# Clamped decay differences of a state-space layer: formed on ScalarE from broadcast fp32 rows instead of by bf16 products on TensorE

## The diff under test

The products over six rows, their operands `csl` and `csr` and the three-way bf16 split of the sums are gone. The sums are stored as fp32 rows in DRAM. For each unit four DMAs spread 512 sums of one head over all 128 partitions (`csb`, 256 KB each, one buffer for each half), and the same sums by token on the partitions (`cj`) are loaded once a group. ScalarE computes `relu(cj - csb)` with `cj` as the bias, 128 columns at a time as each chunk has its own bias column, from SBUF into the same PSUM buffers. ScalarE now waits for VectorE's reading of the buffer, where TensorE did.

```diff
 # sync engine
-            def load_cs(g, v):
+            def load_cs(g, v, half):
                 for head in range(2):
-                    r, h = head * HEADROWS, 2 * v + head
-                    src = cs_dram[g].rearrange("(s h) t -> h s t", h=HPG)[h]
-                    sp.dma_start(csl[r:r + SPLITS, v % 2], src).then_inc(cs_in[v % 2], 16)
-                    sp.dma_start(csr[r + SPLITS:r + CSK, v % 2], src).then_inc(cs_in[v % 2], 16)
+                    sp.dma_start(csb[:, half, head],
+                                 cs_dram[g, 2 * v + head, half * HALF:(half + 1) * HALF].unsqueeze(0)
+                                 .broadcast_to([P, HALF])).then_inc(cs_in[half], 16)
...
+                if not (last and v == UPG - 1):
+                    sp.wait_ge(relu.sem, relu.at(n, 1))
+                    load_cs(g if v < UPG - 1 else g + 1, (v + 1) % UPG, 0)
                 # ... the loads of eb
+                if not (last and v == UPG - 1):
+                    sp.wait_ge(relu.sem, relu.at(n, 3))
+                    load_cs(g if v < UPG - 1 else g + 1, (v + 1) % UPG, 1)
+                if v == 3 and not last:
+                    sp.dma_start(cj[:, (g + 1) % 2], hp_dram[g + 1, :, 3]).then_inc(cj_in, 16)
 # tensor engine
-                def broadcast(i):
-                    b, half = i % 2, i // 2
-                    if i == 0:
-                        pe.wait_ge(cs_in[v % 2], 16 * 4 * ((UPG // 2) * g + v // 2 + 1))
-                    if i >= 2:
-                        pe.wait_ge(glm.sem, glm.at(n, i - 2))
-                    elif not (first and v == 0):
-                        pe.wait_ge(glm.sem, glm.at(n - 1, i + 2))
-                    r = slice(i % 2 * HEADROWS, i % 2 * HEADROWS + CSK)
-                    for c in range(4):
-                        t = slice(half * HALF + c * P, half * HALF + (c + 1) * P)
-                        m = pe.matmul(pc[b][:, c * P:(c + 1) * P], csl[r, v % 2, t],
-                                      csr[r, v % 2, t], start=True, stop=True)
-                    m.then_inc(pc_full.sem, 1)
...
-                    broadcast(0)
-                    broadcast(1)
 # ... the x projection, what comes from the states, the transposes
-                broadcast(2)
-                broadcast(3)
 # scalar engine
                 def decay(i):
-                    b = i % 2
-                    act.wait_ge(pc_full.sem, pc_full.at(n, i))
-                    A(pc[b][:], pc[b][:], ACT.Relu, scale=-1.0).then_inc(relu.sem, 1)
+                    b, half = i % 2, i // 2
+                    if b == 0:
+                        act.wait_ge(cs_in[half], 32 * (n + 1))
+                    if i == 0 and v == 0:
+                        act.wait_ge(cj_in, 16 * (g + 1))
+                    if half:
+                        act.wait_ge(glm.sem, glm.at(n, i - 2))
+                    elif not (first and v == 0):
+                        act.wait_ge(glm.sem, glm.at(n - 1, i + 2))
+                    for c in range(4):
+                        m = A(pc[b][:, c * P:(c + 1) * P], csb[:, half, b, c * P:(c + 1) * P], ACT.Relu,
+                              bias=cj[:, g % 2, 4 * half + c, 2 * v + b:2 * v + b + 1], scale=-1.0)
+                    m.then_inc(relu.sem, 1)
                     act.wait_ge(relu.sem, relu.at(n, i))
                     A(pc[b][:], pc[b][:], ACT.Exp, scale=-1.0).then_inc(expd.sem, 1)
 # setup: one fp32 store of the sums where three bf16 stores stood
-                A(csp[:, 0], pb[:], ACT.Copy).then_inc(s_act, 1)
+                A(csf, pb[:], ACT.Copy).then_inc(s_act, 1)
...
-                A(csp[:, 1], res1, ACT.Copy).then_inc(s_act, 1)
-                A(csp[:, 2], res2, ACT.Copy).then_inc(s_act, 1)
...
-                chain(dve.tensor_tensor(res1, pb[:], csp[:, 0], ALU.subtract))
-                chain(dve.tensor_tensor(res2, res1, csp[:, 1], ALU.subtract))
+                chain(dve.tensor_copy(by_group(3), chunk_group_head(T[2])))
```

More of the change, by code:

```diff
@@ L40 @@
 SELK = SPLITS * HPG
-CSK = 2 * SPLITS
-HEADROWS = 32
 ROOT_STEPS = 10
@@ L141, in build @@
         ssq = sb("ssq", [P, L])
-        csl = sb("csl", [HEADROWS + CSK, 2, L], BF16)
-        csr = sb("csr", [HEADROWS + CSK, 2, L], BF16)
+        csb = sb("csb", [P, 2, 2, HALF])
+        cj = sb("cj", [P, 2, NCH, HPG])
         hp = sb("hp", [P, 3, NCH, HPG])
@@ L165, in build @@
         bcraw_in, bcpar_in = sem("bcraw_in"), sem("bcpar_in")
-        cs_in = [sem("cs0_in"), sem("cs1_in")]
+        cs_in, cj_in = [sem("cs0_in"), sem("cs1_in")], sem("cj_in")
         hp_in, hpc_in = sem("hp_in"), sem("hpc_in")
@@ L181, in build @@
         xs_f, xd_f = event("xs_f"), event("xd_f")
-        pc_full = event("pc_full", 4)
         relu = event("relu", 4)
@@ L224, in build @@
         SETUP_DVE_X, SETUP_DVE_ADT, SETUP_DVE_CS = 4, 21, 23
-        SETUP_DVE_DIFF, SETUP_DVE_R1, SETUP_DVE_R2, SETUP_DVE_HP = 24, 25, 26, 28
-        SETUP_ACT_W, SETUP_ACT_ABS, SETUP_ACT_A, SETUP_ACT_CS0, SETUP_ACT_CHUNK = 3, 4, 6, 7, 8
-        SETUP_ACT_R1, SETUP_ACT_CS, SETUP_ACT = 10, 11, 12
+        SETUP_DVE_DIFF, SETUP_DVE_HP = 24, 27
+        SETUP_ACT_W, SETUP_ACT_ABS, SETUP_ACT_A, SETUP_ACT_CS, SETUP_ACT_CHUNK, SETUP_ACT_T3 = (
+            3, 4, 6, 7, 8, 9)
+        SETUP_ACT = 10
         hid = hs[:].rearrange("p s k t -> p (s k t)").bitcast(F32).rearrange("p (c n) -> p c n", c=NCH)
@@ L270, in build @@
         T = [acc[:].rearrange("p c n -> p (c n)")[:, i * L:(i + 1) * L] for i in range(4)]
-        hpx = accg[:][:, 0:6].rearrange("p c n -> p (c n)").rearrange("p (g k c h) -> p g k c h", g=G, k=3,
+        hpx = accg[:].rearrange("p c n -> p (c n)").rearrange("p (g k c h) -> p g k c h", g=G, k=4,
                                                              c=NCH)
-        csp = ys[:, 0, 0:3, :]
+        csf = st[:].rearrange("p c n -> p (c n)")
         e127 = xsf[:, 0:P]
         dtb, alog = yt[:, 0:P], yt[:, P:2 * P]
-        res1, res2 = eb[:], ssq[:]
         def chunks(t):
@@ L363, in step @@
                             load_bc(0, 1)
[L364 to L367, removed]
+                    sp.wait_ge(s_act, SETUP_ACT_CS)
+                    sp.dma_start(cs_dram.rearrange("g h t -> (g h) t"), csf).then_inc(s_cs, 16)
                     sp.wait_ge(s_dve, SETUP_DVE_HP)
+                    sp.dma_start(cj[:, 0], hpx[:, 0, 3]).then_inc(cj_in, 16)
+                    sp.wait_ge(s_cs, 16)
+                    load_cs(0, 0, 0)
                     sp.dma_start(hp[:, 0:2], hpx[:, 0, 0:2]).then_inc(hp_in, 16)
[L370 to L373, removed]
+                    load_cs(0, 0, 1)
                     sp.wait_ge(s_act, SETUP_ACT)
                     sp.dma_start(ecs_dram.rearrange("g h t -> (g h) t"), sq[:]).then_inc(s_ecs, 16)
-                    load_cs(0, 1)
-                    sp.dma_start(hp_dram[:, :, 0:3].rearrange("g p k c h -> p g (k c h)"),
+                    sp.dma_start(hp[:, 2], hpx[:, 0, 2]).then_inc(hpc_in, 16)
+                    sp.dma_start(hp_dram.rearrange("g p k c h -> p g (k c h)"),
                                  hpx.rearrange("p g k c h -> p g (k c h)")).then_inc(s_hp, 16)
@@ L399, in step @@
                                  .broadcast_to([HD, L])).then_inc(eb_in.sem, 16)
[L400 to L406, removed]
+                if not (last and v == UPG - 1):
+                    sp.wait_ge(relu.sem, relu.at(n, 3))
+                    load_cs(g if v < UPG - 1 else g + 1, (v + 1) % UPG, 1)
+                if v == 3 and not last:
+                    if first:
+                        sp.wait_ge(s_hp, 16)
+                    sp.dma_start(cj[:, (g + 1) % 2], hp_dram[g + 1, :, 3]).then_inc(cj_in, 16)
                 if not (last and v >= UPG - 2):
@@ L556, in step @@
                 opening = first and v == 0
-                if not opening:
-                    broadcast(0)
-                    broadcast(1)
                 pe.wait_ge(wsplit.sem, wsplit.at(n))
@@ L734, in before @@
                 A(T[3], T[3], ACT.Exp).then_inc(s_act, 1)
-                act.wait_ge(s_dve, SETUP_DVE_R1)
-                A(csp[:, 1], res1, ACT.Copy).then_inc(s_act, 1)
-                act.wait_ge(s_dve, SETUP_DVE_R2)
-                A(csp[:, 2], res2, ACT.Copy).then_inc(s_act, 1)
                 A(sq[:], pb[:], ACT.Exp).then_inc(s_act, 1)
@@ L850, in step @@
                 if first and v == 1:
-                    act.wait_ge(s_cs, 16 * SPLITS)
+                    act.wait_ge(s_cs, 16)
                     act.wait_ge(s_ecs, 16)
+                    act.wait_ge(s_hp, 16)
                 if not (first and v == 0):
@@ L990, in before @@
                 assert made[0] == SETUP_DVE_DIFF
-                chain(dve.tensor_tensor(res1, pb[:], csp[:, 0], ALU.subtract))
-                assert made[0] == SETUP_DVE_R1
-                dve.wait_ge(s_act, SETUP_ACT_R1)
-                chain(dve.tensor_tensor(res2, res1, csp[:, 1], ALU.subtract))
-                assert made[0] == SETUP_DVE_R2
```

(8 more changed lines are left out.)

## The computation

```python
zxbcdt = hidden_states @ in_proj_w.T                 # gate, x, B, C, dt
dt = softplus(dt + dt_bias);  Adt = -exp(A_log) * dt
A_cumsum = cumsum(Adt within a chunk)
L = exp(segment_sum(Adt))      # exp(cs[i] - cs[j]) for i >= j, else 0
Gm = einsum('bcihn,bcjhn->bhcij', C, B)
Y_diag = einsum('bhcij,bcjhd->bcihd', Gm * L, xs)
states, Y_off = ...            # the part between chunks
y = (Y_diag + Y_off + D * x) * silu(gate)
y = grouped_rms_norm(y) * norm_w @ out_proj_w.T      # then norms and linear layer
```

## The kernel as it stood

| | before |
|---|---|
| median of three runs | 1744.95 us |
| time of the profiled execution | 1742.02 us |
| its span in the profile | 1740.2 us |
| TensorE busy | 1631.0 us (94%) |
| VectorE busy | 1477.0 us (85%) |
| ScalarE busy | 1121.4 us (64%) |
| GpSimd busy | 884.9 us (51%) |
| moved by DMA | 104.97 MB |
| granted TensorE clock, mean | 0.97 |

### Its profile

One profiled execution on the slowest core, in us unless ns is written; L12 is line 12 of the kernel. 1 busy time (PEld: TensorE's weight loads), 2 busy tenths in 40 slices (PEclk: granted clock), 3 DMA queues, 4 the chain that ended last, 5 costly groups with the idle time before them and its releaser, 6 DMA issues.

```text
span 1740.2 us, 27864 instructions
## 1 busy us (share of the span) xinstructions
PE 1631.0 (94%) x10944; PEld 964.0 (55%) x10944; DVE 1477.0 (85%) x2073; ACT 1121.4 (64%) x1584; POOL 884.9 (51%) x431
## 2 busy tenths in 40 slices
PE   4689999999999999999999999999999999999745
PEld 2255556555565556555665556555665566655422
DVE  5789988889888887888888888898888888898688
ACT  3467676667766676667766676667766676666233
POOL 2134444674456543673456643673356643773352
PEclk9899999999999999999999999999999999999877
DMA  3041222111221222112221222112211222121201
GB/s 111 23 136 50 63 66 70 56 55 52 73 63 38 63 66 70 56 47 61 74 62 38 63 66 70 56 45 63 73 56 44 63 66 59 57 61 38 91 1 49
DMA packets 51466, 104.97 MB, mean 60 GB/s; under 512 B 16264, under 2 KB 19976, under 8 KB 51336
## 3 DMA queue, kind: packets, MB, share of 16 engines
q1 hardware_dynamic: 51336, 103.19, 20.2%
HBM read 97.98 MB, written 4.98 MB: 59 GB/s over the span
## 4 chain that ended last, share of the span: by engine, by line
PE 78%; DVE 12%; ACT 4%; issue 4%; POOL 1%; POOLq 0%; ACTq 0%; DVEq 0%
PE pa L431 19%; PE pa L433 18%; PE pa L432 18%; PE pd L536 5%; PE pb L591 5%; PE pb L621 5%; PE pb L576 2%; DVE bcT L1004 2%; DVE st L1180 2%; PE pc L521 2%; DVE xT L1004 2%; DVE gl L1132 1%; PE pa L631 1%; PE pd L682 1%; PE pa L682 1%
## 5 line engine op out<-in xcount | busy, mean ns | idle before, releaser
L1004 DVE SCALAR_TENSOR_TENSOR xT<-xpad,par,xT 128x1024 f32<-128x1024 f32 x192 | 431.0, 2245 | 6.7 <-ACT xT L778 2.2
L431 PE MATMUL pa<-hs,ws 128*128 128x512 bf16 x1024 | 393.6, 384 | 11.2 <-ACT bcT L755 8.0
L432 PE MATMUL pa<-hs,ws 128*128 128x512 bf16 x1024 | 392.7, 383 | 0.0
L433 PE MATMUL pa<-hs,ws 128*128 128x512 bf16 x1024 | 392.6, 383 | 0.0
L1393 POOL TENSOR_TENSOR yt<-yt,eb 128x896 f32<-128x896 f32 x64 | 133.4, 2085 | 442.0 <-DVE eb L1054 442.0
L1398 POOL TENSOR_TENSOR ys<-yt,ys 128x1024 bf16<-128x1024 f32 x64 | 150.0, 2344 | 208.6 <-ACT ys L801 208.6
L431 PE MATMUL pa<-wo,ys 128*128 128x512 bf16 x512 | 197.6, 386 | 11.5 <-DVE sd L1077 4.0
L862 ACT ACTIVATE zT<-pa 128x512 f32<-128x512 f32 x128 | 75.9, 597 | 200.0 <-PE pa L433 199.9
L1132 DVE TENSOR_TENSOR gl<-pc,cbm 128x512 f32<-128x512 f32 x256 | 171.7, 682 | 36.3 <-ACT pc L821 36.1
L432 PE MATMUL pa<-wo,ys 128*128 128x512 bf16 x512 | 196.8, 384 | 0.0
L433 PE MATMUL pa<-wo,ys 128*128 128x512 bf16 x512 | 196.6, 384 | 0.0
(11 more groups left out here) (168 smaller groups left out, 2970.9 us busy)
## 6 DMA issues: line engine op xcount, KB each, us to landing
raw<-in_w_sets SPq DMA_DIRECT2D x65, 512.0 KB, 3.7
eb<-ecs_dram SPq DMA_DIRECT2D x128, 256.0 KB, 4.0
rawo<-in_wo_w SPq DMA_DIRECT2D x64, 256.0 KB, 3.5
bcraw<-in_bc_w SPq DMA_DIRECT2D x16, 256.0 KB, 2.8
accg<-in_hT SPq DMA_DIRECT2D x2, 1024.0 KB, 6.1
csl<-cs_dram SPq DMA_DIRECT2D x128, 6.0 KB
csr<-cs_dram SPq DMA_DIRECT2D x128, 6.0 KB
hs<-in_hidden SPq DMA_DIRECT2D x1, 2048.0 KB, 11.8
```

What stands on the lines that cost most here:

```text
L431: pe.matmul(out, lhi, rhi, start=start, stop=False)
L432: pe.matmul(out, lhi, rlo, start=False, stop=False)
L433: return pe.matmul(out, llo, rhi, start=False, stop=stop)
L1004: dve.scalar_tensor_tensor(dst, xpad[:, i:i + L], taps[:, i:i + 1], dst, ALU.mult, ALU.add).then_inc(ev_sem, 1)
```

## Measured

Run time stayed within half a per cent, down by 0.36%.

| | before | after |
|---|---|---|
| median of seven runs each | 1743.07 us | 1737.9 us |
| ratio, with its 95% interval | | 0.9964 [0.9954, 0.9973] |
| span in the profile | 1740.2 us | 1735.7 us |
| TensorE busy | 1631.0 us | 1589.9 us |
| VectorE busy | 1477.0 us | 1516.8 us |

The account below looks back on a forecast made before the run. The prediction took TensorE to bound the repeated stage: 1745 us, less 43.5 us for the removed products, plus 8 us given back, about 1709 us, with 8 in 10 between 1694 and 1735 us.

Parts of the forecast that it names:

- TensorE bounds the repeated stage: From 800 to 1000 us, TensorE was taken as the bound: busy 199.64 of 200 us, VectorE 171.91, ScalarE 135.12.
- its sixteen small products a unit: Removing these bf16 products from TensorE saves 0.68 us a unit, 43.5 us over 64 units, all on the path.
- A pass of 128 columns: ScalarE's Relu: 250 ns a pass, four 1.0 us where one took 0.59, 1.7 us more a unit.
- The added work on ScalarE fits in idle time: ScalarE would be busy about 149 of some 195 us; it waited 30.1 us for TensorE before the gate's Silu.
- 5 us to VectorE in two units of a group: Where the next group's B and C are convolved, VectorE releases TensorE: 0.3 us given back in each such unit.
- 3 us to banks that ScalarE frees late: Some 3 us of the gain given back to banks that ScalarE frees later.
- The strongest way to a slower kernel: 128-column activations cost 400 ns, ScalarE needs 4 us more a unit and becomes the bound, near 1775 us; slower 0.12.
- The added DMA of 1 MB a unit: Rows of sums add 1 MB a unit to a DMA share of 0.21, each half requested most of a unit ahead.

## Afterwards

### Why the forecast of 1709 us missed 1737.9 us

The main cause of the small gain is the Relu split into four passes a quarter. It takes 2.6 us a unit more of ScalarE, which runs the copy and the square of the gated y later. GpSimd's passes over them then lie more on VectorE's convolutions, whose instructions grow from 2245 to 2381 ns. VectorE's busy time goes from 1477 to 1517 us, and its share of the chain of waits from 12% to 48%, while TensorE's falls from 78% to 24%. With one Relu pass of 512 columns instead of four the kernel took 1712.3 us, 26 us less and 3 us from the forecast. With the four passes kept but GpSimd's two passes over y (its low part and the sum of its squares) cut to one column it took 1704.2 us. With one Relu and the two narrow passes it took 1701.9 us: the four passes cost 26 us beside GpSimd's full passes and 2 us beside narrow ones.

- TensorE bounds the repeated stage, and its sixteen small products a unit, 0.34 us for eight on the chain of waits, are worth 43.5 us: the bound was right for the kernel before, and the size is shown in part. TensorE's busy time fell by 41 us. The most that two kernels show is some 35 us: with GpSimd's two passes narrow in both, the kernel before took 1737.3 us and the one without the products, at one Relu a quarter, 1701.9 us. Where the other 8 us went stays open.
- A pass of 128 columns was estimated at 250 ns, four a quarter at 1.7 us more a unit: too small. The passes were 364 ns long and, overlapping, 309 ns apart; over the kernel the Relus took 316.5 us instead of 150.4, which is 2.6 us a unit. The estimate took the slope from longer passes, and these had no bias read from a column: one pass of 512 columns with such a bias, and with its source in SBUF, took 688 ns instead of 588. The Trainium skill, page ScalarE: Activation LUTs, section What ACT_TABLE_LOAD costs, states about 280 ns plus 0.833 ns a column with a bias from a column, and an overlap of about 93 ns between passes; by that an estimate is 387 ns, or 294 ns apart. The trace, with 364 and 309 ns, agrees within some 6%.
- The added work on ScalarE fits in idle time, so it costs nothing: the step that failed. ScalarE did have that time (158.42 of 200 us busy after), but it is not the sum of its idle time that counts, it is what waits behind the delayed passes. GpSimd waited 273.0 us for the copy of y after the change, 208.6 us before it, and 202.2 us with one Relu pass a quarter. In a unit of the first group the copy of y ran 2.35 us later and the three instructions of the convolution took 7.64 us instead of 6.31. Three such instructions on B and C with no GpSimd pass beside them took 3.9 us.
- The forecast gave back 8 us of the 43.5: 5 us to VectorE in two units of a group and 3 us to banks that ScalarE frees late. The gain fell short of 43.5 us by 38 us. VectorE was busy for 171.91 of 200 us before, some 21 us of a unit's 24.6, which left 3 us to a unit of TensorE that was to shrink by 0.7 us. With one Relu pass a quarter, where the convolutions stay at 2279 ns, this room was enough for 1712.3 us; at 2381 ns it was not. In the first and last group, where TensorE has less to do, the change lost 4.9 and 3.9 us.
- The strongest way to a slower kernel, ScalarE as the bound at 400 ns a pass, near 1775 us: at 364 ns the passes were nearly that long, but 309 ns apart, and ScalarE was 3% of the chain of waits after the change and VectorE 48%.
- The added DMA of 1 MB a unit is no cost: with the rows of sums spread over 8 partitions instead of 128, and 62 MB less traffic, the kernel took 1735.7 us, the same within the intervals.

No run separates how much of the 26 us is collision and how much is VectorE's waits for ScalarE. The profiles of the two kernels with one and with four passes speak for the collisions: VectorE is busy for 1488.7 and 1516.8 us, 28 us more, and idle for 221.1 and 218.9 us, nearly the same, although its waits for ScalarE and GpSimd together grow by 6 us. The run with narrow passes takes away the collisions but also gives VectorE idle time (326 us) that hides waits.

### What to carry to other kernels

Work that moves to an engine with idle time must be followed to what that engine releases next: here 2.6 us a unit on an engine 64% busy cost 26 us through two other engines. When the bound engine gets relief, look at the next one's busy time in the same stretch, and at which of its instructions grow when a third engine's passes slide over them. Passes with a column as bias should be priced at their own width, since the fixed part of a 128-column pass is most of it: between 688 ns at 512 columns and 364 ns at 128 a column is 0.84 ns, an estimate that leaves 256 of the 364 ns.

### What the runs showed of the hardware

VectorE and GpSimd slow each other where both read SBUF. In one unit of the first group GpSimd's low part of y took 2.87 us when all of it lay beside VectorE's convolution, and 2.14 us in the kernel before, where most of it lay beside VectorE passes that read PSUM. The convolution's mean was 1284 ns for B and C and 2245 to 2381 ns for x, with the same shape. VectorE's product of the decay and C·B, with an operand in PSUM, kept its 681 to 685 ns in every kernel. A single gate product, both of whose inputs are in SBUF, took 3.13 us when GpSimd's pass over the weights (`ws`) had started just before it, and 1.23 us in a unit where GpSimd was idle. From the kernel after the change, two lines of the timeline and the piece of the chain of waits inside the long one, then the short one:

```profile
811.38 2.13 POOL L1348 TENSOR_TENSOR ws<-raw,ws 128x1024 bf16<-128x1024 f32 x1
811.46 3.13 DVE L1039 TENSOR_TENSOR yt<-yt,zT 128x1024 f32<-128x1024 f32 x1 [0.29 <-POOL yt L1371]
...
811.50 3.02 issue
...
156.06 1.23 DVE L1039 TENSOR_TENSOR yt<-yt,zT 128x1024 f32<-128x1024 f32 x1
```

The Trainium skill, page SBUF — State Buffer, section SBUF: two separate sides, says that the two share a pair of ports, held by one of them for a whole instruction, when the VectorE instruction has two SBUF inputs and GpSimd's reads SBUF. The traces agree: 3.13 us is about the 2.13 us of GpSimd's instruction and the 1.23 us of VectorE's own, one after the other. So the same instructions cost more or less by the order in time in which the two engines reach them.

A bias read from a column of SBUF, with the source in SBUF instead of PSUM at the same time, cost 100 ns a pass (688 against 588 ns at 512 columns). With such a bias and in place in PSUM, the 128-column passes were 349 ns long and 278 ns apart (284.6 us for 1024); from SBUF to PSUM 364 and 309 ns. So the source makes some 15 of the 100 ns in a pass's length, by these 128-column passes, and the bias the rest.
